# A graph layer on one core: the gathers of a group are let go in three parts, at later events on TensorE

**Profiler page.** How to read it: one execution, slowest core, us unless ns; L and a number is a source line. 1 busy time by engine, 2 the same in 40 slices (tenths; PEclk the granted TensorE clock), 3 DMA queues, 4 the chain that set the end, 5 groups by cost and what they waited for, 6 DMA issues and landing times.

```text
span 3608.7 us, 75353 instructions
## 1 busy us (share of the span) xinstructions
PE 3341.3 (93%) x19140; PEld 2546.3 (71%) x19140; DVE 3085.1 (85%) x7165; ACT 1039.6 (29%) x1687; POOL 2609.0 (72%) x2767
## 2 busy tenths in 40 slices
PE   4899999999999999999999999999999999999996
PEld 2677777767677777777777777777777767777775
DVE  7888888988888888888988888888888988888887
ACT  1222232323223232232323222232232323223233
POOL 7777777777777777777777777777777777777750
PEclk9999999999999999999999999999999999999998
DMA  7112121122212212121122212212121122212110
GB/s 172 37 36 40 36 50 36 38 41 42 43 36 44 41 38 41 35 49 35 38 40 44 40 35 44 40 38 40 36 48 36 37 41 43 40 35 49 35 25 10
DMA packets 336115, 151.90 MB, mean 42 GB/s; under 512 B 225566, under 2 KB 291135, under 8 KB 335638
## 3 DMA queue, kind: packets, MB, share of 16 engines
q0 software_dynamic: 88224, 90.52, 13.3%
q1 hardware_dynamic: 245574, 55.57, 7.4%
q10 hardware_dynamic: 1840, 0.34, 0.1%
HBM read 136.56 MB, written 9.62 MB: 41 GB/s over the span
## 4 chain that ended last, share of the span: by engine, by line
PE 52%; DVE 27%; issue 9%; DVEq 3%; ACT 1%; ACTq 0%
PE pick_ps L1122 32%; PE z_ps L1085 8%; PE in_ps L1058 5%; PE z_ps L1079 4%; DVE z_ps L817 4%; DVE pair L821 4%; DVE every L813 3%; DVE edge_in L788 3%; DVEq L773 2%; DVE kept L868 2%; DVE kept L864 2%; PE agg_ps L1096 2%; DVE key_diag L844 2%; DVE dst_rel L784 1%; PE agg_ps L1105 1%
## 5 line engine op out<-in xcount | busy, mean ns | idle before, releaser
L525 POOL DMA_INDIRECT edge_in<-in_x_dram,src_i x2757 | 2607.8, 946 | 888.0 <-issue 807.3
L1122 PE MATMUL pick_ps<-parts,rows_T 128*128 128x512 f32 (+1 forms) x8736 | 2091.8, 391 | 163.6 <-DVE kept L864 102.1
L1122 PEld LDWEIGHTS pick_ps<-parts,rows_T 128*128 128x128 f32 x8736 | 1568.8, 188 | 542.7 <-DVE kept L864 135.2
L613 ACT ACTIVATE z_ps<-z_ps,zero_col 128x512 f32<-128x512 f32 x391 | 258.9, 662 | 2426.2 <-DVE z_ps L802 2426.2
L1058 PEld LDWEIGHTS in_ps<-ident,edge_in 128*128 128x128 f32 x3128 | 336.8, 141 | 331.1 <-issue 316.6
L802 DVE TENSOR_TENSOR z_ps<-z_ps,b_rep 128x512 f32<-128x512 f32 x391 | 272.9, 698 | 238.3 <-PE z_ps L1085 238.3
L1058 PE MATMUL in_ps<-ident,edge_in 128*128 128x128 f32 x3128 | 429.3, 280 | 11.6 <-DVE edge_in L788 11.6
L1079 PE MATMUL z_ps<-in_T,w_in 128*64 128x512 f32 x782 | 408.6, 604 | 19.5 <-issue 18.2
L1085 PE MATMUL z_ps<-w_bd,h_T 128*128 128x128 f32 x3128 | 414.2, 275 | 10.9 <-DVE pair L824 10.9
L605 ACT COPY in_T<-in_ps 128x1024 f32<-128x1024 f32 x391 | 396.6, 1014 | 45.4 <-PE in_ps L1058 12.7
L1080 PE MATMUL z_ps<-in_T,w_in 128*64 128x512 f32 x782 | 408.7, 604 | 0.0
(11 more groups left out here) (101 smaller groups left out, 1686.3 us busy)
## 6 DMA issues: line engine op xcount, KB each, us to landing
edge_in<-in_x_dram SPq DMA_DIRECT2D x4096, 0.2 KB
edge_in<-in_x_dram,src_i POOLq DMA_INDIRECT x2757
ea<-in_edge_attr_dram SPq DMA_DIRECT2D x48, 512.0 KB
w_in<-node_terms SPq DMA_DIRECT2D x391, 12.0 KB
node_terms<-h_T SPq DMA_DIRECT2D x12, 256.0 KB, 2.4
node_terms<-lot_T SPq DMA_DIRECT2D x12, 256.0 KB, 2.3
y<-in_x_dram SPq DMA_DIRECT2D x15, 192.0 KB
term<-node_terms SPq DMA_DIRECT2D x15, 192.0 KB
```

The lines of the kernel that those rows point to most:

```text
L525: pool.indirect_dma_start(out=edge_in[:, to_slot, t, XS], out_offset=None, in_=x[:, :], in_offset=bass.IndirectOffsetOnAxis(ap=indices[:, ...
L1122: last = nc.tensor.matmul(pick_ps[r][:, 0:(b - a) * H], rows_T[:, i % HOTS, c, :], parts[:, j, a:b, :].rearrange("p k f -> p (k f)"), star ...
```

**Starting point.**

| | before |
|---|---|
| median of 3 runs | 3611.63 us (3610.57 to 3613.51) |
| profiled execution, time | 3610.64 us |
| profiled execution, span | 3608.7 us |
| PE busy | 3341.3 us (93%) |
| DVE busy | 3085.1 us (85%) |
| POOL busy | 2609.0 us (72%), plus 807.3 us of gaps between gathers put down to issue |
| ACT busy | 1039.6 us (29%) |
| chain that ended last | PE 52%, DVE 27%, issue 9% |

**Task.**

```python
m_in = jnp.concatenate([x[src], x[dst], edge_attr], axis=-1)
h = jax.nn.silu(m_in @ W1 + b1)
messages = jax.nn.silu(h @ W2 + b2)
agg = jax.ops.segment_sum(messages, dst, num_segments=x.shape[0])
node_in = jnp.concatenate([x, agg], axis=-1)
x = _layernorm(x + jax.nn.silu(node_in @ W3 + b3), axis=-1)
```

**Modification.** Of the up to 8 gathers that refill a slot for group v, with w = v - 12 the group that held the slot, the first three now wait for the transposes of group w+2 (before: of group w), the next two for the middle of the pick pieces of step w, a new semaphore counted by PE once per step, and the others for the second layer of group w+1. All three events lie in step w on PE. The number of gathers, their order, and what they read and write stay as they were. PE gets one more increment per step, on a matmul that it issues anyway.

```diff
+    SECOND_PART, THIRD_PART = 3, 5
...
+    HALFWAY = [(2 * u + 1) * PER_BODY * NP // (2 * B) for u in range(B)]
+    assert [spot(n) for n in HALFWAY] == list(range(B))
...
+        s_halfway = sem("half_of_pieces_done")
...
                 def refill(k, v, tiles):
 
-                    pool.wait_ge(s_in_T, done(k, v - S))
-                    pool.nop(nofuse=True)
-                    fill(k, v, tiles)
+                    w = v - S
+                    indices = indices_of(k, v)
+                    for t in range(tiles):
+                        if t == 0:
+                            pool.wait_ge(s_in_T, done(k, w + 2))
+                            pool.nop(nofuse=True)
+                        if t == SECOND_PART:
+                            pool.wait_ge(s_halfway, done(k, w))
+                            pool.nop(nofuse=True)
+                        if t == THIRD_PART:
+                            pool.wait_ge(s_z2, done(k, w + 1))
+                            pool.nop(nofuse=True)
+                        gather_tile(indices, v % S, t, s_xg[v % S])
...
-            def pick_piece(k, i, piece):
+            def pick_piece(k, u, i, piece):
...
+                half = i * NP + piece == HALFWAY[u]
+                last = None
                 for j in range(PARTS):
-                    last = nc.tensor.matmul(pick_ps[r][:, 0:(b - a) * H], rows_T[:, i % HOTS, c, :],
+                    first, last = last, nc.tensor.matmul(pick_ps[r][:, 0:(b - a) * H], rows_T[:, i % HOTS, c, :],
                                             parts[:, j, a:b, :].rearrange("p k f -> p (k f)"),
                                             start=(c == 0 and j == 0), stop=(done_with and j == PARTS - 1))
                 if done_with:
                     last.then_inc(s_round, 1)
+                if half:
+                    first.then_inc(s_halfway, 1)
```

More of the change, by code:

```diff
@@ L521, in _, with gather_tile @@
                            allow_small_or_imprecise_dtypes=True).then_inc(s_const, 1)
-            def gather(indices, to_slot, tiles, arrived):
-                for t in range(tiles):
+            def gather_tile(indices, to_slot, t, arrived):
                     pool.indirect_dma_start(
@@ L528, in gather, with indices_of @@
                     ).then_inc(arrived, 16)
-            def fill(k, v, tiles):
+            def gather(indices, to_slot, tiles, arrived):
+                for t in range(tiles):
+                    gather_tile(indices, to_slot, t, arrived)
+            def indices_of(k, v):
                 q, column_of = ring(v)
@@ L534, in fill @@
                     pool.nop(nofuse=True)
-                gather(src_i[:, q, column_of, :], v % S, tiles, s_xg[v % S])
+                return src_i[:, q, column_of, :]
             for g in range(S):
-                fill(0, g, tiles_of(g))
+                gather(indices_of(0, g), g, tiles_of(g), s_xg[g])
             pool.wait_ge(s_flag, 1)
@@ L1130, in pieces @@
                     if spot(piece) == u:
-                        pick_piece(k, piece // NP, piece % NP)
+                        pick_piece(k, u, piece // NP, piece % NP)
             general = pe.value_load(flags_i[0:1, 0:1], min_val=0, max_val=1)
```

**Forecast.** The prediction took TensorE and VectorE in turn to set the steady steps, 8.94 us each over 390 steps, with GpSimd off that path. A small gain gave 3611.6 - 2 = 3610 us, range 3596 to 3623 us.

**Outcome.** The edit hardly moved the run time (+0.18%).

The changed kernel takes 3616.80 us (median of 38 runs, 3610.62 to 3621.06), the kernel before 3610.03 us (38 runs, 3607.15 to 3615.68). The ratio is 1.0018, with a 95% interval of 1.0013 to 1.0023: slower by 6.8 us, small but clear of the noise. The profiled execution took 3619.61 us (span 3617.8).

What follows compares the result with a forecast made beforehand.

Steps and rivals of the forecast that it cites:

- GpSimd is off the path and stays off it: Gathers: 8.8 us per step against 8.94, last gather 87 us before the last transposes; two more waits per group might add 0.1.
- The rival that was named: Three waits per group cost over 0.3 us, GpSimd falls 0.2 us per step behind: about 3630 us; slower had 0.25.
- One more semaphore increment per step on TensorE costs nothing: TensorE, each step: the added increment was taken as nothing.
- Gathers lengthen small VectorE operations that they overlap: VectorE's small operations: the one at line 787 took 0.40 us once and 0.23 us when no gather ran.
- GpSimd's idle time only moves within a step: GpSimd: idle 0.2 us per step moves from behind the transposes to before the third part; only a few us, likelier won.
- 0.05 us per step over all steps alike: Gathers against small VectorE operations: 0.05 us per step assumed won or lost over 390 steps.
- on the chain about half of the time: VectorE: share of time it was assumed to set the steps, used to weigh the 0.05 us per step.
- its 10 us: Whole kernel: 0.05 us per step won or lost, VectorE on the chain half the time, 390 steps: 10 us.
- The sum has no term for TensorE's clock: Whole kernel: the sum was 3611.6 - 2 = 3610 us, with nothing entered for TensorE's clock.
- within 0.2%: Whole kernel: the case of a time within 0.2% of the kernel before, chance 0.41.
- the forecast leaned to faster: Whole kernel: chance of faster 0.34, of slower 0.25; a gain of 2 us entered in the sum.

**Why the prediction was wrong.**

**The main cause.** The change made the kernel 6.8 us slower (3616.80 against 3610.03 us) because TensorE's clock fell to half more often, in step 13 of the loop body of 24 steps: four times in the profiled execution against once before, each time for about 3.4 us, which cost 1.6 to 1.7 us. Each fall but one stood behind 2.28 to 2.31 us in which TensorE waited for VectorE (the other, in a second trace, behind 1.78). The run that shows it: with four matmuls that nobody reads (1.06 us) put into that wait and nothing else changed, the changed kernel took 3609.10 us in place of 3614.84, and the kernel before with the same matmuls 3607.78 in place of 3608.66. Of the loss 1.3 us were left.

**What makes TensorE idle there.** VectorE selects the rows that TensorE picks by matmul, and TensorE waits for that before its next pick matmuls. Step 13 is where it waits longest, as VectorE also works on the layer norm in these steps: 1.48 to 1.62 us before (2.28 in one body), 1.59 to 1.75 after and 2.28 to 2.31 in five bodies of fifteen. VectorE is later because its small one-tensor operations (a cast or a tensor_scalar) meet GpSimd's gathers in another phase. One that starts about 0.45 to 0.7 us into a gather ends only with the gather (0.47 and 0.37 us in place of 0.23 and 0.17, in step 12 of one body). Per body this costs 2.39 us before and 2.39 after, but in steps 10 to 13 it went from 0.20 to 0.67 us. Body by body the traces tie it to the wait: 1.15 to 1.17 us of lengthening in these steps in the five bodies with 2.28 us of idle time or more, 0.37 to 0.41 in six with 1.68 to 1.70, while VectorE's own idle time was 1.66 to 1.67 us in all of them. With the four operations in a two-tensor form, that idle time was at most 1.21 us and the change was worth 1.3 us (3574.98 against 3573.68 us). That form is also shorter by itself, so this half of the chain of causes rests on the traces, body by body, and no run isolates it.

The Trainium skill states a mechanism that fits (SBUF — State Buffer, Who interferes with whom): GpSimd and VectorE share one pair of ports; a cast or a tensor_scalar in a two-port mode and a GpSimd operation exclude each other while they last, and a tensor_tensor does not contend with a GpSimd operation that only writes. The rows agree in kind, with a difference: here only starts from about 0.45 us into a gather were held up, for the rest of the gather, and not those in its first 0.4 us. Which ports a gather holds, and when, no run here shows.

Point by point:

- *GpSimd is off the path and stays off it, although it is about 98% occupied and its slots are released two steps later.* Right. Its last gather started 69 us ahead of the last transposes (87 before), and no wait of TensorE for a gather appeared. With the release two steps later but in one part, the profiled execution took 3609.18 us, within 0.6 us of the kernel before. The rival that was named, GpSimd falling behind until TensorE waits for rows, did not come.
- *One more semaphore increment per step on TensorE costs nothing.* Right as far as can be seen: an ordinary loop body takes 215.92 us before and 215.91 after.
- *Gathers lengthen small VectorE operations that they overlap; what the change can do is to win or lose some of that.* Right, and it is where the effect began.
- *GpSimd's idle time only moves within a step, so the average effect of the gathers over all steps changes by a few us at most: 3610 us.* This step failed. The average did not change at all (2.39 us per body in both), but the cost moved between steps, and steps are not worth the same. The forecast took 0.05 us per step over all steps alike; what counted was 0.5 us more per body in the four steps up to the one where TensorE was idle longest. The forecast also took VectorE to be on the chain about half of the time, where the chain that ended last before the change has it at 27% of the span; by that share its 10 us would have been some 5.
- *The sum has no term for TensorE's clock, as if it stayed constant.* This was the missing term, put at nothing without a reason: extra falls times 1.65 us, three of them (5 us) in the profiled pair. Over eleven more runs, the changed kernel's mean granted clock was 0.9917 against 0.9933 for the kernel before, an estimated 5.7 us. The kernel before already had the warning in its profile: one wait of 2.28 us for the picks, and a granted clock of 0.89 over the 15 us around it.
- The rest of the profiled pair's 9.1 us, 1.6 us at the start and 1.6 at the end, is mostly not put down to the change. The first step began at 102.36 us in a second trace of the changed kernel and at 105.62 in the first, against 104.05 before; it goes with the moment at which the granted clock rose from 0.50 to 1.00 at the start (100.0, 104.8 and 101.6 us). In the last steps both kernels run partly at half clock.
- The range (3596 to 3623 us) held the time, and "within 0.2%" was the likeliest case, but the forecast leaned to faster (0.34 against 0.25), and the kernel got slower. That the time was in the range was luck as far as the mechanism goes: nothing in the sum stood for falls of the clock.

**What stays open.** Which idle time brings a fall and which does not: 2.28 and 2.29 us passed once in each of the two traces of the changed kernel without one, while one fall stood behind 1.78 us. With the release two steps later but in one part the kernel took 3609.18 to 3620.22 us; its longer runs had a lower granted clock (0.991 or 0.992 against 0.994), but where these runs lost it no trace shows.

**What to carry to other kernels.**

Where an engine off the path is moved in time, ask not what it costs on average, but which step it now falls on: the step with the longest wait of TensorE can turn half a microsecond into a fall of the clock. Look at the granted clock in short stretches behind the longest idle times before tuning anything else, and fill such an idle time with matmuls that nobody reads (here they cost nothing: 3607.78 us with them and 3608.66 without, in the kernel before), or shorten what it waits for. Small one-tensor operations of VectorE beside a stream of indirect gathers are worth trying in a two-tensor form: here that gave 35 us, five times what the change cost.

**What the runs showed of the hardware.**

- One fall of TensorE's clock to half for about 3.4 us costs 1.6 to 1.7 us here. In the loop bodies the falls stood behind idle times of 1.66 to 2.31 us; other idle times of the same lengths had none behind them (2.28 and 2.29 us once each, and 1.46 to 1.76 us in all fifteen bodies of one execution).
- A VectorE operation of 0.17 to 0.29 us that starts about 0.45 to 0.7 us into a gather of 0.94 us ends with it; one that starts in its first 0.4 us is not touched. The lengthening was at most 0.25 us.
- On 128x8 elements the two-tensor form took 0.16 to 0.17 us and the tensor_scalar 0.22 to 0.23, even where no gather was in the way.
- GpSimd's three waits per group hardly cost it pace: gathers plus idle time came to 3521 us after, against 3496 before. Waiting for events took 66 us more (145 against 79), and the gaps put down to issue 39 us less (768 against 807), so part of a wait takes the place of a gap.
